# One stream of steps with 28 maxima products ahead, row-packed heads and a fused mask in the attention cores of head size 8

### What is the reference?

```python
L1_attn:  q, k, v = qkv[:, :, 0..2] -> (B, 16, 512, 8)
          logits = einsum('bhqd,bhkd->bhqk', q, k) / sqrt(8)
          logits = logits + (1.0 - tril) * (-1.0e10)
          out = einsum('bhqk,bhkd->bhqd', softmax(logits), v)
L1_ffn:   attn = einsum('bhqd,bhkd->bhqk', q, k) / sqrt(8)      # q, k rotated; no mask
          sa = einsum('bhqk,bhkd->bhqd', softmax(attn), v)
L2_attn:  scores = where(tril, einsum('bhtd,bsd->bhts', q, k) / sqrt(8), -inf)
          attn = einsum('bhts,bhsd->bhtd', softmax(scores), v)
```

### Which lines change?

The three cores become one stream of numbered steps without loops. Maxima products run 28 steps ahead and go by query tile first. Two heads share a partition range each (rows 0 to 63 and 64 to 127) of one q and one k tile, so the products read 48 or 64 partitions instead of 128, and the second k tile and the v tile are gone: v is read where the preparation left it. Six banks, then four for maxima and transposes and three for scores, are assigned ahead by `give_banks`. In the masked cores the mask product is replaced by an addition in the maximum instruction, which also writes its result into the bank; in the unmasked core one maximum instruction spans the two neighbouring banks of a pair of heads. Products with v are issued in two parts, and a few products whose result is not used are added (`pe_keep_busy`, and one of 384 columns before each transpose in the masked cores). GpSimd's small addition before each masking goes.

```diff
 TERM_ROWS = len(Q_TERMS) * DH
-MAX_ROW = 64
+HALF_ROWS = 64
+MAX_ROW = TERM_ROWS
...
         self.ident = sb("ident", [P, P])
-        self.bank = [ctx.enter_context(nc.psum_tensor(f"bank{i}", [P, 512], F32)) for i in range(8)]
+        self.banks = ctx.enter_context(nc.psum_tensor("banks", [P, 8, 512], F32))
+        self.bank = [self.banks[:, i, :] for i in range(8)]
...
-    eng.dma_start(q_st[g][0:TERM_ROWS, :, :], q_rows).then_inc(staged[g], 16)
-    eng.dma_start(kM_st[g][0:TERM_ROWS, :, :], k_rows).then_inc(staged[g], 16)
-    eng.dma_start(kE_st[g][0:TERM_ROWS, :, :], k_rows).then_inc(staged[g], 16)
-    eng.dma_start(v_st[g][:, :, :, :], v_pad[:, bass.ts(b, TPS), heads, :]).then_inc(staged[g], 16)
...
+    q_rows, k_rows = (scr.rearrange("j (d h) t -> (j d) h t", h=HEADS) for scr in qk_scr)
+    for r in range(2):
+        heads, rows = slice(GROUP * g + 2 * r, GROUP * g + 2 * r + 2), slice(HALF_ROWS * r, HALF_ROWS * r + TERM_ROWS)
+        eng.dma_start(q_st[g][rows, :, :], q_rows[:, heads, tokens]).then_inc(staged[g], 16)
+        eng.dma_start(k_st[g][rows, :, :], k_rows[:, heads, tokens]).then_inc(staged[g], 16)
...
-                    sp.wait_ge(v_kept, 1)
                 if u > 2 and u % 2:
-                    load_group(sp, 0, u // 2 - 1, qk_scr, v_pad, staging, staged)
+                    load_group(sp, 0, u // 2 - 1, qk_scr, staging, staged)
...
-            if consts:
-                mask, identb = consts
-                nc.vector.tensor_copy(mask[:, :], w["mask"][:, :])
-                nc.vector.tensor_copy(identb[:, :], env.ident[:, :])
+            if mask is not None:
+                nc.vector.memset(mask[:, 0:SEQ - P], 0.0)
+                nc.vector.tensor_copy(mask[:, SEQ - P:SEQ], w["mask"][:, :])
...
-    q_st = [st.sb(f"q_st{s}", [P, GROUP, SEQ], BF16) for s in range(SLOTS)]
-    kM_st = [st.sb(f"kM_st{s}", [P, GROUP, SEQ], BF16) for s in range(SLOTS)]
...
+    q_st, k_st = ([st.sb(f"{n}{s}", [P, 2, SEQ], BF16) for s in range(SLOTS)] for n in ("q_st", "k_st"))
...
-            for tile in (*kE_st, *kM_st[:2]):
-                last = nc.vector.memset(tile[:, :, :].rearrange("p h t -> p (h t)").bitcast(F32), 0.0)
-            last.then_inc(zeroed, 1)
-            dve.wait_ge(zeroed, 1)
-            for tile in kE_st:
-                nc.vector.memset(tile[MAX_ROW:MAX_ROW + M_PARTS, :, :], -1.0)
+            for tile in k_st:
+                for r in range(2):
+                    nc.vector.memset(tile[HALF_ROWS * r + 32:HALF_ROWS * (r + 1), :, :], -1.0)
...
+            for tile in q_st:
+                for r in range(2):
+                    nc.gpsimd.memset(tile[HALF_ROWS * r + 32:HALF_ROWS * (r + 1), :, :], 0.0)
...
-    E_BANKS, M_BANKS = (4, 2) if causal else (2, 4)
-    FIRST_BANKS = 4
-    T_STEP = 3
-    e_bank, m_bank, o_bank, t_bank = env.bank[0:E_BANKS], env.bank[E_BANKS:E_BANKS + M_BANKS], env.bank[6], env.bank[7]
+    UNITS = BATCH * GROUPS
+    AHEAD = STEPS + 3 * STEPS // 4
+    o_bank = env.bank[7]
...
+    def half(r):
+        return slice(HALF_ROWS * r, HALF_ROWS * r + TERM_ROWS)
+    def with_max(r):
+        return slice(HALF_ROWS * r, HALF_ROWS * (r + 1))
+    def m_step(n):
+        i, s = divmod(n, STEPS)
+        qt, j, r = TPS - 1 - s // GROUP, s % GROUP // 2, s % 2
+        return i, s, qt, j, r, 2 * TPS * r + TPS * j + qt
+    def e_step(n):
+        i, s = divmod(n, STEPS)
+        kt, j, r = s // GROUP, s % GROUP // 2, s % 2
+        return i, s, kt, j, r, 2 * r + j
...
+    def give_banks():
+        held = {}
+        def give(key, banks, n):
+            bank = banks[n % len(banks)]
+            bank_of[key], before[key] = bank, held.get(bank)
+            held[bank] = key
+        every, maxima, scores = (0, 1, 2, 3, 4, 5), (0, 1, 2, 3), (4, 5, 6)
+        for n in range(STEPS):
+            give(("m", n), every, n)
+        give(("t", 0), every, STEPS)
+        for n in range(STEPS, AHEAD):
+            give(("m", n), every, n + 2)
+        used = 0
+        for n in range(0, M_LAST, 2):
+            for k in range(2):
+                give(("e", n + k), scores, n + k)
+            if turns_at(n):
+                give(("t", turns_at(n)), maxima, used)
+                used += 2
+            for k in range(2):
+                if n + k + AHEAD < M_LAST:
+                    give(("m", n + k + AHEAD), maxima, used)
+                    used += 1
+    def turns_at(n):
+        i, s = divmod(n + AHEAD - 2, STEPS)
+        return i - 1 if s == 0 and i <= UNITS else 0
...
+    def wait_bank(pe, key):
+        if before[key] is None:
+            return
+        kind, n = before[key]
+        if kind == "m":
+            pe.wait_ge(max_done, maxima_to(n))
+        elif kind == "t":
+            pe.wait_ge(m_split, n + 1)
+        else:
+            pe.wait_ge(exp_done, n + 1)
+    def maxima_to(n):
...
+        return n + 1 if causal else n // 2 + 1
...
+    def pe_m(pe, n):
+        i, s, qt, j, r, _ = m_step(n)
+        g = i % GROUPS
         if s == 0:
...
-        mm = nc.tensor.matmul(out[:, 0:keys_to(qt)], q_st[g][:, h, qt * P:(qt + 1) * P], kM_st[g][:, h, 0:keys_to(qt)],
-                              start=True, stop=not causal)
+            pe.wait_ge(staged[g], 64 * (i // GROUPS + 1))
+        wait_bank(pe, ("m", n))
+        nc.tensor.matmul(env.bank[bank_of["m", n]][:, 0:keys_to(qt)], q_st[g][half(r), j, qt * P:(qt + 1) * P], k_st[g][half(r), j, 0:keys_to(qt)],
+                         start=True, stop=True).then_inc(m_ready, 1)
+    def pe_t(pe, i):
+        pe.wait_ge(max_done, maxima_to(STEPS * (i + 1) - 1))
+        wait_bank(pe, ("t", i))
         if causal:
-            mm = nc.tensor.matmul(out[:, qt * P:(qt + 1) * P], identb[:, :], mask[:, :], start=False, stop=True)
...
+            nc.tensor.matmul(env.bank[bank_of["t", i]][:, P:SEQ], env.ident[:, :], env.xT[:, P:SEQ], start=True, stop=True)
+        nc.tensor.transpose(env.bank[bank_of["t", i]][0:STEPS, 0:P], rowmax[i % 2][:, :], env.ident[:, :]).then_inc(turned, 1)
...
+    def pe_e(pe, n):
+        i, s, kt, j, r, _ = e_step(n)
+        g = i % GROUPS
         if s == 0:
-            pe.wait_ge(m_rows[g], 16 * M_PARTS * (b + 1))
-        pe.wait_ge(exp_done, (GROUPS * b + g) * STEPS + s + 1 - E_BANKS + EXP0)
-        nc.tensor.matmul(e_bank[s % E_BANKS][:, q_from(kt):SEQ], kE_st[g][:, h, kt * P:(kt + 1) * P],
-                         q_st[g][:, h, q_from(kt):SEQ], start=True, stop=True).then_inc(e_ready, 1)
...
+        nc.tensor.matmul(env.bank[bank_of["e", n]][:, q_from(kt):SEQ], k_st[g][with_max(r), j, kt * P:(kt + 1) * P],
+                         q_st[g][with_max(r), j, q_from(kt):SEQ], start=True, stop=True).then_inc(e_ready, 1)
...
+    def pe_v(pe, i, kt, part):
+        b, g = divmod(i, GROUPS)
...
+        if part == 0:
+            if causal:
+                pe.wait_ge(masked, TPS * i + kt + 1)
+            else:
+                pe.wait_ge(exp_done, STEPS * i + GROUP * (kt + 1))
+            if kt == 0 and i:
+                pe.wait_ge(o_kept, i)
+        middle = (q_from(kt) + SEQ) // 2
+        cols = slice(q_from(kt), SEQ) if whole else (slice(q_from(kt), middle), slice(middle, SEQ))[part]
+        for h in range(GROUP):
+            mm = nc.tensor.matmul(o_bank[32 * h:32 * (h + 1), cols], v_pad[:, TPS * b + kt, GROUP * g + h, :],
+                                  probs[:, kt, h, cols], start=kt == 0 and part == 0, stop=kt == TPS - 1 and (whole or part == 1))
+        if whole or part:
+            mm.then_inc(pv_done, 1)
...
+    def pe_keep_busy(pe):
+        for _ in range(4):
+            nc.tensor.matmul(o_bank[:, :], env.ident[:, :], env.xT[:, 0:SEQ], start=True, stop=True)
+    def dve_max(dve, n):
+        i, s, qt, j, r, col = m_step(n)
+        bank = bank_of["m", n]
         if causal:
...
+            dve.wait_ge(m_ready, n + 1)
+            src, out = env.bank[bank][:, 0:keys_to(qt)], rowmax[i % 2][:, col:col + 1]
+            nc.vector.tensor_tensor_reduce(out=src, in0=src, in1=mask[:, SEQ - keys_to(qt):SEQ], scale=1.0,
+                                           scalar=-3.0e38, op0=ALU.add, op1=ALU.max, accum_out=out).then_inc(max_done, 1)
+        elif r:
+            dve.wait_ge(m_ready, n + 1)
+            nc.vector.tensor_reduce(rowmax[i % 2][:, col - 2 * TPS:col + 1:2 * TPS], env.banks[:, bank - 1:bank + 1, :], AX.X,
+                                    ALU.max).then_inc(max_done, 1)
...
+    def dve_split(dve, i):
         dve.wait_ge(turned, i + 1)
-        rows = t_bank[0:STEPS, 0:P]
-        nc.vector.tensor_copy(m_part[g % 2][:, 0, :], rows).then_inc(split_step, 1)
+        rows = env.bank[bank_of["t", i]][0:STEPS, 0:P]
+        nc.vector.tensor_copy(m_part[i % 2][:, 0, :], rows).then_inc(split_step, 1)
...
-            nc.gpsimd.tensor_tensor(tock[:, kt:kt + 1], tick[:, :], tick[:, :], ALU.add)
...
+    def act_exp(act, n):
+        i, s, kt, _, _, h = e_step(n)
+        if s % GROUP == 0 and i:
```

(168 more changed lines are left out.)

72 lines of the change are left out of this document (10 added, 62 removed).

### Where does the old version spend its time?

The page is one execution under the profiler, slowest core; times in us unless marked ns, Lnnn a source line. Parts: engine busy times, 40 slices in busy tenths (PEclk is TensorE's granted clock), DMA queues, the critical chain, the costliest instruction groups (busy, mean ns, idle before and its releaser), DMA issues. The chain is left out here.

```text
span 2419.5 us, 31456 instructions
## 1 busy us (share of the span) xinstructions
PE 1896.1 (78%) x8382; PEld 934.8 (39%) x8458; DVE 1774.8 (73%) x3305; ACT 1016.7 (42%) x1969; POOL 883.1 (36%) x835
## 2 busy tenths in 40 slices
PE   4989988989383798569996983898755888839997
PEld 2433333433162343422223441444621233337775
DVE  4788888787646775368883485874367999879998
ACT  1334333334232466025774101565145666525553
POOL 3567666666302133120001013232102666634443
PEclk8899999999686899679998897999685988859998
DMA  2000000000002652153430005541002000020000
GB/s 86 3 5 5 3 5 5 3 5 3 27 1 83 124 86 45 55 147 58 71 57 2 0 1 158 90 82 34 4 16 53 0 0 0 0 88 1 0 0 18
DMA packets 104886, 86.17 MB, mean 36 GB/s; under 512 B 20978, under 2 KB 99316, under 8 KB 104148
## 3 DMA queue, kind: packets, MB, share of 16 engines
q1 hardware_dynamic: 104788, 85.02, 15.8%
HBM read 46.71 MB, written 19.92 MB: 28 GB/s over the span
## 5 line engine op out<-in xcount | busy, mean ns | idle before, releaser
L503 PE MATMUL bank<-stg_kM_st,stg_q_st 128*128 128x512 bf16 (+3 forms) x726 | 240.1, 340 | 67.6 <-PEq L265 53.0
L2168 ACT ACTIVATE l0a_core_probs<-bank 128x512 f32<-128x512 f32 x256 | 152.1, 598 | 326.4 <-PE bank L2081 320.6
L521 PE MATMUL bank<-stg_q_st,stg_kE_st 128*128 128x512 bf16 (+3 forms) x748 | 236.6, 332 | 20.3 <-ACT l1f_core_probs L584 6.1
L1483 POOL TENSOR_TENSOR l3scan_hc<-l3scan_state,l3scan_c_sb 128x512 f32<-128x512 f32 x128 | 162.2, 1270 | 81.9 <-DVE l3scan_state L1465 74.2
L555 DVE TENSOR_REDUCE l1f_core_rowmax<-bank 128x1 f32<-128x512 f32 x256 | 158.8, 679 | 36.6 <-PE bank L503 27.5
L2008 DVE TENSOR_REDUCE l0a_core_rowmax<-bank 128x1 f32<-128x512 f32 x256 | 168.8, 664 | 18.9 <-PE bank L1988 17.2
L1423 PE MATMUL bank<-l3scan_hc,ident 128*128 128x512 f32 x256 | 152.9, 688 | 30.2 <-DVE l3m_zs L1475 21.0
L584 ACT ACTIVATE l1f_core_probs<-bank 128x512 f32<-128x512 f32 x256 | 139.3, 598 | 80.9 <-PE bank L521 77.1
L2198 POOL TENSOR_TENSOR l0a_core_total<-l0a_core_total,l0a_core_probs 128x1024 f32<-128x1024 f32 x64 | 155.0, 2422 | 8.6 <-ACT l0a_core_probs L2168 1.6
L1988 PE MATMUL bank<-l0a_core_k_hi,l0a_core_q_split 128*128 128x512 f32 x256 | 150.4, 595 | 9.2 <-DVE l0a_core_rowmax L2008 5.4
L1465 DVE TENSOR_TENSOR_SCAN l3scan_state<-l3scan_decay,bank 128x512 f32<-128x512 f32 x128 | 153.9, 1208 | 1.5 <-ACT l3scan_decay L1445 1.5
(11 more groups left out here) (503 smaller groups left out, 4354.1 us busy)
## 6 DMA issues: line engine op xcount, KB each, us to landing
l3g_w<-in_l3f_w SPq DMA_DIRECT2D x18, 256.0 KB, 5.9
stg_v_st<-l1a_v_v_pad SPq DMA_DIRECT2D x16, 256.0 KB, 5.1
stg_v_st<-l1f_v_v_pad SPq DMA_DIRECT2D x16, 256.0 KB, 5.1
stg_v_st<-l2a_v_v_pad SPq DMA_DIRECT2D x16, 256.0 KB, 4.9
stg_q_st<-l1a_q_scr SPq DMA_DIRECT2D x16, 192.0 KB, 3.4
stg_kM_st<-l1a_k_scr SPq DMA_DIRECT2D x16, 192.0 KB, 4.3
stg_kE_st<-l1a_k_scr SPq DMA_DIRECT2D x16, 192.0 KB, 4.9
stg_q_st<-l1f_q_scr SPq DMA_DIRECT2D x16, 192.0 KB, 3.4
```

The lines of the kernel that those rows point to most:

```text
L503: mm = nc.tensor.matmul(out[:, 0:keys_to(qt)], q_st[g][:, h, qt * P:(qt + 1) * P], kM_st[g][:, h, 0:keys_to(qt)], start=True, stop=not causal)
L521: nc.tensor.matmul(e_bank[s % E_BANKS][:, q_from(kt):SEQ], kE_st[g][:, h, kt * P:(kt + 1) * P], q_st[g][:, h, q_from(kt):SEQ], start=True, ...
L1483: nc.gpsimd.tensor_tensor(hc[n % HC_RING][:, :], state[n % RING][:, :], c_sb[n % RING][:, :], ALU.mult).then_inc(hc_done, 1)
L2168: nc.scalar.activation(probs[p % 2][:, kt, h, :], e_bank[(p + s + (s >= SUM_AT)) % 2][:, :], ACT.Exp, scale=scale).then_inc(exp_done, 1)
```

### How fast was the old version?

| | us |
|---|---|
| time, median of 3 runs (lowest, highest) | 2423.06 (2419.83, 2424.79) |
| the profiled execution: its own time / its span | 2421.45 / 2419.5 |
| busy: TensorE, VectorE, ScalarE, GpSimd | 1896.1, 1774.8, 1016.7, 883.1 |
| masked core of layer 1: first maxima product, first and last exponential | 795.6, 811.0, 963.7 |
| unmasked core: first maximum, first and last exponential | 1076.5, 1097.8, 1296.8 |
| one maximum over 128 columns / over 512 columns (shortest; median) | 0.268; 0.680 |
| masked core of layer 2: first maximum, first and last exponential | 1511.8, 1526.9, 1680.6 |

### What did the forecast say?

In the attention cores no engine was taken to wait for one partner alone. Masked cores 30, unmasked core 24 and clearing 6 us sum to 60, with some more from loop edges: 2358 us predicted, 2322 to 2400 at 8 in 10.

### What happened to the run time?

Run time went down by 2.3%.

| | before | after |
|---|---|---|
| median us (lowest, highest), 4 runs each | 2423.52 (2419.83, 2424.79) | 2366.00 (2364.22, 2368.07) |
| ratio after to before, 95% interval | | 0.9765 [0.9748, 0.9782] |
| profiled execution: its own time / span | 2421.45 / 2419.5 | 2364.22 / 2362.2 |
| TensorE's mean granted clock | 0.874 | 0.866 |

A forecast was written before the change was run, and what follows sets the result against it.

The forecast's parts named there:

- Unmasked core, forecast 24 us less: Unmasked core: a unit of four heads falls from 12.4 to 11.1 us, 21 us, and 3 at the start: 24.
- eight instructions on two banks replace sixteen: Unmasked core's maxima: two banks cost about 1.2 us an instruction; a unit of VectorE becomes 10.3 us with its splits.
- ScalarE's exponentials at their full 597 ns: Unmasked core: ScalarE needs 16 times 597 ns and a copy, 10.2 us a unit, nearly tying with VectorE.
- Masked cores, forecast 15 us each: Two masked cores, 30 us: units of about 8.8 us, 0.7 less, give 11 to 12 a core; 3 more before first exponential.
- a wait between product and maximum: Masked core: VectorE idles 25.7 us, mostly for the mask product (219 ns) that follows each product in only two banks.
- 3 us more from 28 instead of 32 steps: Start of each masked core: fewer steps before the first exponential save 3 us.
- The allowance of 30 to 50 ns for the accumulated output: Masked cores: extra time allowed for the adding maximum, over a two-operand VectorE instruction of 0.69 us on 512 columns.
- Clearing, forecast 6 us: Clearing of staging tiles on VectorE: 15 us becomes about 9 with eight fills of 1,024 columns, 6 us saved.
- The way to slower: TensorE gets a lower clock, products lengthen, the adding maximum costs 100 ns more: about 2440 us; slower 0.05.
- some more from the loop edges: Loop edges: an unspecified further saving added to the sum of 60 us.

### Why the prediction held, and where it missed

The main cause is in the unmasked core, which gave 41.7 of the 57.3 us between the profiled spans, by two things that are each needed. The products of two heads now run side by side in two halves of TensorE's array: with all else kept but taller products in turn, at the same clock, the core's stream, its exponentials from first to last, was 201.9 us instead of 157.6 (199.0 before). And scores have a third bank: with two, the stream was 197.3 us, some 5 us of it by a lower clock (0.94 instead of 1.00). With neither it was 205.8. So each is worth 4 to 9 us without the other and about 40 with it. The time of one unit (four heads of one batch) at full clock says the same without the clock in it: 13.22 us with neither, 13.14 with the third bank alone, 12.15 side by side alone, 10.00 with both (12.54 before). VectorE's idle time before its maxima (24.8 us in 160 before, 3.6 in 130 after) is where it shows.

The Trainium skill's TensorE: Matmul & The Clock Gate, The mechanism (Part 3), says that products placed on different row groups overlap; the trace agrees, a pair of 512 columns with the two heads on different halves of the rows taking 0.39 us, where a pair that reads all 128 rows took 0.60. The Trainium skill's TensorEngine Tiling (Array Packing), PSUM Bottleneck, adds that tiling does not speed up the emptying of PSUM, and this core agrees too: one exponential over a bank took 597 ns before and 600 after.

- Unmasked core, forecast 24 us less (unit 12.4 to 11.1, 3 at the start): direction right, size too small. Measured 41.7, of which 41.4 in the stream and 0.3 at the start. The failed step is the mechanism: "eight instructions on two banks replace sixteen" was taken as the saving, and side-by-side products and the third score bank were left out. With single maxima and all else kept the stream was 0.9 us longer and the whole kernel took 2362.05 us (2366.00 with double ones, intervals overlapping). The sum also counted ScalarE's exponentials at their full 597 ns, 10.2 us a unit with a copy. In the trace after, each begins before the last has ended: 208 of them fill 111.9 us, 0.54 each, 8.6 a unit.
- Masked cores, forecast 15 us each: measured 3.5 and 4.6. The stream gave 8.0 and 9.1, not 11 to 12: a unit took 9.1 us, not 8.8. That the mask product was the cost held: with it put back on TensorE and a plain maximum behind it, on the kernel with products in turn and at full clock, the stream was 153.6 us instead of 144.5. That it cost as a wait between product and maximum, as the prediction has it, is not shown, for TensorE was nearly full in both (39.0 and 39.2 of 40 us). Four maxima banks were needed beside it: with two, 175.2 us. The sum left out the unused products of 384 columns before each transpose, which fill 11.0 us of TensorE in 110 (24 instructions); what they cost or bring was not tested.
- "3 us more from 28 instead of 32 steps": failed. From first maximum to first exponential the masked cores took 19.5 and 19.6 us instead of 15.0 and 15.1. Four unused products run there, 5.3 us at a clock that was 0.50 until then, and the sum left them out. They paid for themselves: without them the first scores ran at 0.50, and the three cores took 508.0 instead of 507.0 us. But the step would have failed without them too, with 16.5 us. The four maxima that the shorter lead leaves out of it are the shortest, of 128 columns: the twelve behind the transpose fill 6.2 us, where sixteen filled 6.4. And VectorE waits 1.95 us for the first transpose, which now follows an unused product, instead of 0.48.
- The allowance of 30 to 50 ns for the accumulated output was right: back to back, the first sixteen adding maxima, four of each width, filled 7.2 us and sixteen plain ones 6.7, 30 ns less each. In the stream it does not show, where waits part the maxima: 194 adding ones filled 88.2 us and 194 plain ones 89.7. The extra accumulator read of 0.13 us runs beside the next one.
- Clearing, forecast 6 us: 14.9 us became 9.0 (eight fills of 0.91 us, 0.25 apart). Right.
- The way to slower, a lower clock through less TensorE work, did not come: 1.00 in all three cores' streams but for 0.96 near the end of one. It was near, though: with both heads on the same 64 rows the mean clock was 0.51 over the unmasked core's 348 us, with TensorE busy 345 of them, and the kernel took 2588.48 us.

So the total was met by luck, by two errors that cancel: 18 us too little in the unmasked core, 22 us too much in the masked ones. The prediction's "some more from the loop edges", 5 us of its total, had no row behind it. The 3.0 us saved between the first masked core and the unmasked one, the 1.4 us beyond the clearing before the first masked core, and -2.7, +1.3 and +4.2 us in stretches that the change does not touch or hardly, were not tested. Nor was the new order of steps by itself: with neither side-by-side products nor a third score bank the new kernel's unmasked unit took 13.22 us, more than the 12.54 before.

### What carries over to other kernels?

Where three engines are nearly tied, ask which resource lets them wait for each other: cutting VectorE's work by 5 us in 130 gave nothing, while one bank more and products side by side gave 40 us, and neither did so alone. Before counting instructions, look at which rows of the array each product reads: here two products of half height gained when they sat in different halves, and with both in the same half the kernel took 2588.48 us, at a lower clock. Read added "useless" work with the granted clock around it before calling it cost.

### What did the runs show of the hardware?

- TensorE was at 0.50 of its full clock (1.2 GHz of 2.4) while busy 49.7 of 50 us: products of 48 and 64 rows in the same half, in turn, had it for nearly all of 348 us (mean 0.51). Products of 96 and 128 rows in the same order had 1.00. Why was not settled.
- Two products of 512 columns in different halves of the rows: the next pair begins 0.23 us later, against 0.44 when each reads 96 or 128 rows, both at a clock of 1.00.
- Products of 48 rows and of 128 in turn start further apart: 0.31 us from one of 512 columns to the mask product behind it and 0.16 from that to the next, against 0.22 and 0.06 with 96 rows, both at a clock of 1.00. Layer 1's masked stream was 181.7 us with the first and 153.6 with the second.
- VectorE's adding maximum over 512 columns, reading and writing a PSUM bank, starts every 0.64 to 0.65 us, and its accumulator read of 0.13 us is hidden beside the next.
